# Writing out the batch loop of the attention and the token-pair loop of the feed-forward part of a transformer block

## Chip, cores and metric

The kernel runs on one core of one Trainium2 chip. The metric is the device time of one execution in microseconds (us). TensorE's clock has two levels, 1.2 and 2.4 GHz; the profile gives the granted one as a share, 1.00 or 0.50.

## What is computed

One transformer block with modulated layer norms, on x of 4 batches x 1024 tokens x 512, 16 heads of 32. Cut to its core:

```python
mod = (_silu(L0_c) @ L0_wmod).reshape(L0_c.shape[0], 6, 1, -1)
sa, ca, ga, sb, cb, gb = (mod[:, 0], mod[:, 1], mod[:, 2], mod[:, 3], mod[:, 4], mod[:, 5])
ga = (2 * (ga >= 0) - 1) * jnp.maximum(jnp.abs(ga), 0.25)      # gb likewise
h = _layernorm(x, axis=-1) * (1 + ca) + sa
x = x + ga * _L0_attn_ref(h, Wq, Wk, Wv, Wo)    # rotary q and k, causal softmax attention
h = _layernorm(x, axis=-1) * (1 + cb) + sb
x = x + gb * _L0_ffn_ref(h, w_gate_up, w_down)  # (silu(gate) * up) @ w_down.T, 2048 wide
```

## The kernel before

The program has four parts, one after the other: `project` (layer norm, q, k and v, in tiles of 512 tokens), `attend`, `merge` (output projection, residual, second layer norm) and `mlp`. Each opens a block in which the five engines have programs of their own: PE (TensorE), DVE (VectorE), ACT (ScalarE), POOL (GpSimd) and SP, which issues DMAs. They are kept in step by counting semaphores. Nothing is scheduled: each engine does its instructions in the order in which the code writes them, and every order is written by hand. Operands of matmuls are split into a high and a low part (names that end in h and l), and most products are three matmuls.

**Attention.** `attend` walks over 4 batches (b) and, in each, over 4 groups (g) of 4 heads. One call of an engine's `group(b, g, first, last)` is that engine's share of one group: PE multiplies keys by queries (`attend_trans`, line 952), ACT takes exponentials (`attend_probs`, line 1109), POOL masks and adds, PE multiplies by the values (line 968) and by ones for the row sums (line 984). Among these, PE and DVE already make the row maxima of the following group (`attend_score`, lines 116, 122 and 131). A group's end on DVE is marked by two additions (line 1041). SP loads q, k and v of group g of the next batch as soon as those of this batch have been used (`stage`, line 907 on), about 3.5 MB for a group, so these transfers run just after every group's end.

**The batch loop.** The helper `batches(engine, group)`, lines 873 to 881, makes the sequence of groups for one engine. Batch 0 is written out with `first` set and batch 3 with `last` set. Batches 1 and 2 are one body of instructions in a loop of the engine's own sequencer (`engine.Fori(1, B - 1)`), which runs twice. So each engine has one jump back, from the end of batch 1 to the start of batch 2. In the body, b lives in a register: the values that semaphores are compared with, and the addresses of transfers, are computed by register instructions, in both rounds. In batches 0 and 3 they are constants.

**Feed-forward part.** `mlp` walks over 4 pairs of token tiles (b, 1024 tokens each). For each of 16 slices j of the hidden width it makes seven products on half-size operands (`feed.product`, line 1662, 42 matmuls for a slice), and then, j by j, the down projection (`project_down`, line 1795, 24 matmuls for a slice): 1056 matmuls of 512 columns for a pair. ACT and POOL split operands into high and low parts (`feed_w..h` line 1563, `feed_w..l` line 1569, `mlp_wd..h` and `mlp_wd..l` lines 1851 and 1958, `mlp_hid..h` line 1845); DVE sums weights (`mlp_sums`, lines 1534 to 1539) and gates. Near the end of a pair the weights of the next pair's first slices are split in the same way, for every pair but the last.

**The pair loop.** `pairs(engine, pair)`, lines 1716 to 1721, is built as `batches` is: pair 0 and pair 3 are written out, pairs 1 and 2 are a loop body that runs twice, with one jump back for each engine.

`project` has a loop of its own (line 715 and others), which the change leaves.

Of the kernel before, what the change touches and what calls it, by code (L numbers as in the profile page):

```python
# [25 lines left out]
B, S, D = 4, 1024, 512  # L26
# [10 lines left out]
NG = H // HG  # L37
# [722 lines left out]
def attend(nc, top, to_come, x, woT, gates, q_d, k_d, v_d, ctx_d):  # L760
# [62 lines left out]
    with ExitStack() as ctx:  # L823
# [48 lines left out]

        def batches(engine, group):

            for g in range(NG):
                group(0, g, True, False)
            with engine.Fori(1, B - 1) as b:
                for g in range(NG):
                    group(b, g, False, False)
            for g in range(NG):  # L880
                group(B - 1, g, False, True)

        block = ctx.enter_context(nc.Block())

# [1 line left out]
        def _(sp):  # L886
# [43 lines left out]
            for g in range(2, NG):  # L930
                stage(0, g)
            sp.wait_ge(top.v_stored, top.V_STORED)
            batches(sp, group)
            store(B - 1, NG - 1, 1)
            sp.wait_ge(x_in, 2 * DMA)
# [5 lines left out]
        def _(pe):  # L941
# [74 lines left out]
            for i in range(HG):  # L1016
                scores(0, 0, 0, i)
            batches(pe, group)

            pe.wait_ge(side_lo_done, 2)  # L1020
# [7 lines left out]
        def _(dve):  # L1028
# [32 lines left out]
            def group(b, g, first, last):  # L1061
# [17 lines left out]
                if last and g >= NG - 2:  # L1079
                    for item in (0,) if g == NG - 2 else range(1, len(to_split)):  # L1080
                        (hi, lo), unsplit = to_split[item]
                        dve.wait_ge(side_hi_done, (item + 1) * KT)
                        nc.vector.tensor_tensor(lo[:], unsplit[:], raw(hi[:]), ALU.subtract).then_inc(side_lo_done, 1)

            batches(dve, group)
            for piece in range(3):
                reciprocal(B - 1, NG - 1, 1, piece)
# [586 lines left out]
def mlp(nc, banks, feed, w_downT, gates, x1_d, out):  # L1674
# [4 lines left out]
    with ExitStack() as ctx:  # L1679
# [35 lines left out]

        def pairs(engine, pair):

            pair(0, True, False)
            with engine.Fori(1, B - 1) as b:
                pair(b, False, False)  # L1720
            pair(B - 1, False, True)

        @block.sync
        def _(sp):
# [14 lines left out]
            def pair(b, first, last):  # L1739
# [27 lines left out]
                if not last:  # L1767
                    for n in range(2, 4):
                        feed.load_weights(sp, b + 1, n, False)

            pairs(sp, pair)
            for s in range(SUBS):
                store(B - 1, s)
# [3 lines left out]
        def _(pe):  # L1777
# [22 lines left out]
            def pair(b, first, last):  # L1800
# [10 lines left out]
                for j in range(1, NJ):  # L1811
                    project_down(b, j, range(SUBS), first)

            pairs(pe, pair)

        @block.scalar
        def _(act):
# [35 lines left out]
            def pair(b, first, last):  # L1853
# [22 lines left out]
                for j in range(1, NJ):  # L1876
# [3 lines left out]
                    if not last:  # L1880
                        for k, n in steps(SPLIT, j):
                            feed.rows_hi(act, b + 1, n, None, False, k)
                        for n, group in SPLIT_WEIGHTS.get(j, ()):
                            feed.weight_hi(act, b + 1, n, group, sums[:], False)

            pairs(act, pair)

        @block.vector
# [156 lines left out]
```

## Time and profile before

| | |
|---|---|
| device time, median of 3 runs (lowest, highest) | 2065.03 us (2061.34, 2068.54) |
| profiled execution: its own time | 2065.6 us |
| its span, first to last instruction | 2063.8 us |
| mean granted clock of TensorE | 0.989 |
| busy PE / DVE / ACT / POOL | 1998.5 / 1230.0 / 954.1 / 1049.0 us |

The profile shows one execution, taken by the hardware. "Busy" counts work alone; register, branch and semaphore instructions are done by an engine's sequencer ahead of the work and stand in the views with a q behind the engine's name. PEld is TensorE's loading of weights, issued by the same sequencer as its matmuls. "Idle before <- X" names what ended an idle time; "issue" says that the profile shows nothing that was waited for. Matmuls overlap, so a matmul's own duration is longer than the distance from one start to the next.

### The profile page before, as it was taken

How to read it: one execution, taken by the hardware profiler on the slowest of the kernel's cores; microseconds unless marked ns; L12 is line 12 of the kernel's file. 1: busy time of each engine (PE TensorE's matmuls, PEld its weight loads, DVE VectorE, ACT ScalarE, POOL GpSimd, SP SyncE). 2: the span in 40 equal slices, each digit the busy share in tenths (PEclk: the TensorE clock that was granted, in tenths of full speed). 3: DMA queues.
4: the chain of work that ended last, by engine and by line, in shares of the span. 5: the costliest groups of instructions: out<-in, count | busy, mean ns of one | idle time of the engine just before them, and what ended most of it. 6: DMA issues, size and time to landing. Idle time of an engine off the chain costs nothing. (4 is left out here: it accounts for less than half of the span.)

```text
span 2063.8 us, 31635 instructions
## 1 busy us (share of the span) xinstructions
PE 1998.5 (97%) x10676; PEld 1464.0 (71%) x10676; DVE 1230.0 (60%) x1907; ACT 954.1 (46%) x1770; POOL 1049.0 (51%) x768
## 2 busy tenths in 40 slices
PE   7999998999998999999988999999999999999998
PEld 6788875455554555554776888888888888888886
DVE  7675765777775777774663555545555546545522
ACT  3222214556554556566555554354533554445522
POOL 4675653334433354354685456744476445654524
PEclk9999999999998999999999999999999999999999
DMA  8545559455355344411663212412133221422113
GB/s 298 206 176 199 176 172 235 94 131 117 84 122 122 76 95 94 124 53 62 247 243 102 77 41 82 133 62 77 52 89 112 81 58 54 134 82 67 42 46 107
DMA packets 166761, 238.64 MB, mean 116 GB/s; under 512 B 8624, under 2 KB 100048, under 8 KB 162768
## 3 DMA queue, kind: packets, MB, share of 16 engines
q1 hardware_dynamic: 161264, 229.27, 37.9%
q10 hardware_dynamic: 5344, 7.37, 1.1%
q8 instruction: 91, 1.49, 0.3%
q14 instruction: 62, 0.51, 0.1%
HBM read 162.67 MB, written 73.42 MB: 114 GB/s over the span
## 5 line engine op out<-in xcount | busy, mean ns | idle before, releaser
L1109 ACT ACTIVATE attend_probs<-attend_trans 128x512 f32<-128x512 f32 (+3 forms) x768 | 336.2, 492 | 270.8 <-PE attend_trans L952 267.8
L131 DVE TENSOR_REDUCE top_maxima<-attend_score 128x1 f32<-128x384 f32 (+3 forms) x330 | 197.0, 633 | 102.4 <-PE attend_score L122 102.2
L1151 POOL TENSOR_SCALAR_AFFINE_SELECT attend_probs<-attend_probs 128x512 f32<-128x512 f32 x128 | 81.3, 635 | 278.0 <-ACT attend_probs L1109 277.9
L131 DVE TENSOR_REDUCE top_first<-attend_score 128x1 f32<-128x512 f32 x240 | 155.6, 685 | 36.2 <-PE attend_score L116 35.4
L968 PE MATMUL attend_acc<-attend_probs,attend_vs 128*32 128x512 f32 (+3 forms) x1536 | 165.2, 502 | 1.1 <-POOL attend_probs L1151 0.7
L1662 PE MATMUL mlp_banks<-feed_rows_h,feed_w1h 128*128 128x512 f32 x448 | 138.4, 390 | 5.0 <-PEq L1196 2.4
L1569 POOL TENSOR_TENSOR feed_w1l<-mlp_sums,feed_w1h 128x768 fp32r<-128x768 f32 (+1 forms) x62 | 81.7, 1318 | 120.7 <-ACT feed_w1h L1563 120.7
L1569 POOL TENSOR_TENSOR feed_w0l<-mlp_sums,feed_w0h 128x768 fp32r<-128x768 f32 (+1 forms) x62 | 80.1, 1291 | 123.3 <-ACT feed_w0h L1563 123.3
L1662 PE MATMUL mlp_banks<-feed_rows_h,feed_w0h 128*128 128x512 f32 x448 | 138.8, 391 | 2.6 <-ACT mlp_hidden L1671 1.4
L1662 PE MATMUL mlp_banks<-feed_rows_l,feed_w1h 128*128 128x512 f32 x448 | 138.4, 390 | 0.0
L1662 PE MATMUL mlp_banks<-feed_rows_h,feed_w1l 128*128 128x512 f32 x448 | 138.3, 390 | 0.0
L1662 PE MATMUL mlp_banks<-feed_rows_l,feed_w0h 128*128 128x512 f32 x448 | 138.3, 390 | 0.0
L1662 PE MATMUL mlp_banks<-feed_rows_h,feed_w0l 128*128 128x512 f32 x448 | 137.8, 389 | 0.0
L1172 POOL TENSOR_TENSOR top_v_out<-attend_probs 128x2048 f32<-128x2048 f32 x16 | 73.5, 4593 | 96.6 <-ACT attend_probs L1109 96.6
L1897 DVE TENSOR_TENSOR mlp_third<-mlp_banks,mlp_third 128x512 f32<-128x512 f32 x64 | 44.2, 691 | 121.7 <-ACT mlp_third L1671 121.7
L1820 ACT ACTIVATE mlp_hidden<-mlp_hidden 128x512 f32<-128x512 f32 x64 | 40.4, 632 | 134.9 <-DVE mlp_hidden L1893 134.9
L469 POOL TENSOR_TENSOR project_r_lo<-project_r,project_r_hi 128x1024 fp32r<-128x1024 f32 x32 | 78.9, 2465 | 44.4 <-ACT project_r_hi L510 44.4
L1662 PEld LDWEIGHTS mlp_banks<-feed_rows_h,feed_w1h 128*128 128x128 f32 x448 | 83.8, 188 | 23.2 <-issue 4.8
L1795 PE MATMUL mlp_banks<-mlp_wd1h,mlp_hid1h 128*128 128x512 f32 x256 | 99.9, 390 | 0.3 <-POOL mlp_wd1l L1958 0.3
L1795 PE MATMUL mlp_banks<-mlp_wd1l,mlp_hid1h 128*128 128x512 f32 x256 | 99.6, 389 | 0.0
L1795 PE MATMUL mlp_banks<-mlp_wd1h,mlp_hid1l 128*128 128x512 f32 x256 | 99.6, 389 | 0.0
L1795 PE MATMUL mlp_banks<-mlp_wd0h,mlp_hid0h 128*128 128x512 f32 x256 | 99.6, 389 | 0.0
(234 smaller groups left out, 4976.3 us busy)
## 6 DMA issues: line engine op xcount, KB each, us to landing
feed_raw<-w_guT SPq DMA_DIRECT2D x62, 512.0 KB, 4.3
mlp_wd_raw<-w_downT SPq DMA_DIRECT2D x64, 256.0 KB, 2.7
project_xt<-x SPq DMA_DIRECT2D x8, 1024.0 KB, 6.6
q_hi<-project_r_hi SPq DMA_DIRECT2D x16, 512.0 KB, 2.8
q_lo<-project_r_lo SPq DMA_DIRECT2D x16, 512.0 KB, 3.7
k_hi<-project_r_hi SPq DMA_DIRECT2D x16, 512.0 KB, 2.8
k_lo<-project_r_lo SPq DMA_DIRECT2D x16, 512.0 KB, 3.7
v<-top_v_out SPq DMA_DIRECT2D x32, 256.0 KB, 3.8
```

Source lines behind the costliest of these rows:

```text
L131: self.nc.vector.reduce_max(to, scored, AX.X).then_inc(self.unit_read, 1)
L469: nc.gpsimd.tensor_tensor(r_lo[n % 2][:], r[n % 2][:], raw(r_hi[n % 2][:]), ALU.subtract).then_inc(r_lo_done, 1)
L968: last = nc.tensor.matmul(acc[i * DK:(i + 1) * DK, 0, off:], vs[g][:, j, i * DK:(i + 1) * DK], probs[s % BUFS][:, i, off:], start=j == 0, ...
L1109: nc.scalar.activation(probs[s % BUFS][:, i, off:], trans[:, (s * HG + i) % RING, off:], ACT.Exp, scale=SCALE).then_inc(exp_done, 1)
L1151: nc.gpsimd.affine_select(block_, block_, [[0, HG], [1, P]], ALU.is_ge, 0.0, base=0, channel_multiplier=-1).then_inc(masked, 1)
L1172: nc.gpsimd.tensor_tensor(total[:], so_far[:], probs[s % BUFS][:], ALU.add).then_inc(added, 1)
L1569: self.nc.gpsimd.tensor_tensor(lo, source, raw(hi), ALU.subtract).then_inc(self.w_lo_done, 1)
L1662: last = self.nc.tensor.matmul(banks[:, j % 2 * 3 + bank], self.w[j % 2][ws][:, w_at, k], self.rows[hs][:, rows_at, k], start=which in (1, ...
L1795: last = nc.tensor.matmul(banks[:, s], hid_s[j % 2][hs][:, s // SUB, s % SUB * P:(s % SUB + 1) * P], wd[j % 2][ws][:], start=j == 0 and on ...
L1820: nc.scalar.activation(hidden[:, j, 0], hidden[:, j, 0], ACT.Silu).then_inc(silu1_done, 1)
L1897: nc.vector.tensor_tensor(third[:, j % 2], banks[:, j % 2 * 3 + 2], third[:, j % 2], ALU.add).then_inc(up2, 1)
```

## The change

Both helpers lose the loop: all four batches and all four pairs are written out, with b a constant everywhere. The calls, their order and their `first` and `last` flags are the same.

```diff
 def batches(engine, group):

-            for g in range(NG):
-                group(0, g, True, False)
-            with engine.Fori(1, B - 1) as b:
+            for b in range(B):
                 for g in range(NG):
-                    group(b, g, False, False)
-            for g in range(NG):
-                group(B - 1, g, False, True)
+                    group(b, g, b == 0, b == B - 1)
...
 def pairs(engine, pair):

-            pair(0, True, False)
-            with engine.Fori(1, B - 1) as b:
-                pair(b, False, False)
-            pair(B - 1, False, True)
+            for b in range(B):
+                pair(b, b == 0, b == B - 1)
```

Every line behind the first helper moves up by 4, behind the second by 6. On each engine two of the three COMPARE_AND_BRANCH instructions go (that of `project` stays), and nearly all register instructions: PE's program has 430 REGISTER_ALU before and 11 now.

PE at the end of the loop body of the attention, before (names are outputs <- inputs; "waits" lists the semaphores that are waited for between the row above and this one, the last of them by the instruction itself):

```order
L968 MATMUL attend_acc<-attend_probs,attend_vs 32x128 x3
L984 MATMUL attend_acc<-top_v_out,attend_ones 32x512 [waits attend_late_added]
L984 MATMUL attend_acc<-top_v_out,attend_ones 32x512 x3
L984 MATMUL attend_acc<-attend_probs,attend_ones 32x128 x4
L877 REGISTER_ALU
L877 COMPARE_AND_BRANCH
```

The branch leads back, once, to the top of the body, before:

```order
L877 ISA
L952 MATMUL attend_trans<-top_q,top_k 128x384 [waits attend_exp_done]
L1008 ISA
L113 ISA [waits top_second_staged]
L116 MATMUL attend_score<-second_k,second_q 128x128 [waits top_unit_read]
L116 MATMUL attend_score<-second_k,second_q 128x128 x3
L122 MATMUL attend_score<-top_mask_r,top_ident_r 128x512
L951 REGISTER_ALU
```

PE at the border between batches 1 and 2, now:

```order
L964 MATMUL attend_acc<-attend_probs,attend_vs 32x128 x3
L980 MATMUL attend_acc<-top_v_out,attend_ones 32x512 [waits attend_late_added]
L980 MATMUL attend_acc<-top_v_out,attend_ones 32x512 x3
L980 MATMUL attend_acc<-attend_probs,attend_ones 32x128 x4
L948 MATMUL attend_trans<-top_q,top_k 128x384 [waits attend_exp_done]
L116 MATMUL attend_score<-second_k,second_q 128x128 [waits top_unit_read,top_second_staged]
L116 MATMUL attend_score<-second_k,second_q 128x128 x3
L122 MATMUL attend_score<-top_mask_r,top_ident_r 128x512
```

The matmuls stand in the same order; the branch and the register instructions (ISA is several of them in one) are gone.

ACT in the down projection of a pair in the loop, where the next pair's first weights are split, before:

```order
L1851 ACTIVATE mlp_wd0h<-mlp_wd_raw 128x512 [waits mlp_down,mlp_wd_in0]
L1524 ISA
L1559 REGISTER_ALU [waits feed_w_in0]
L1563 ACTIVATE feed_w0h<-feed_raw 128x512 [waits feed_product]
L1554 ISA [waits feed_w_in0]
L1563 ACTIVATE feed_w0h<-mlp_sums 128x768 [waits feed_product,feed_summed]
L1844 REGISTER_ALU [waits mlp_hid2,mlp_hid1]
L1845 ACTIVATE mlp_hid1h<-mlp_hidden 128x1024 [waits mlp_down]
```

The same place of pairs 1 and 2 now, which reads as that of pair 0 did already:

```order
L1845 ACTIVATE mlp_wd0h<-mlp_wd_raw 128x512 [waits mlp_down,mlp_wd_in0]
L1559 ACTIVATE feed_w0h<-feed_raw 128x512 [waits feed_product,feed_w_in0]
L1559 ACTIVATE feed_w0h<-mlp_sums 128x768 [waits feed_product,feed_summed,feed_w_in0]
L1839 ACTIVATE mlp_hid1h<-mlp_hidden 128x1024 [waits mlp_down,mlp_hid2,mlp_hid1]
```

The work is in the same order. What an instruction waits for by itself has changed: of the second split, `feed_summed` before and `feed_w_in0` now, with `feed_summed` in a separate semaphore instruction ahead of it.

## Rows read from the trace of the kernel before

**Rows 1.** Busy time by stretch (--windows): attention, one row a group, cut at line 1041.
```profile
core 0: us, PE busy (x) PEld busy (x) DVE busy (x) ACT busy (x) POOL busy (x), PEclk, DMA share, GB/s
444.80:484.00 39.20, 39.20 (x283) 21.26 (x279) 29.32 (x50) 22.82 (x54) 16.75 (x12) 1.00 0.48 109
484.00:523.40 39.40, 39.40 (x287) 21.24 (x279) 29.43 (x50) 23.04 (x54) 16.75 (x12) 1.00 0.48 109
...
601.80:641.10 39.30, 39.30 (x287) 21.25 (x279) 29.44 (x50) 22.81 (x53) 16.74 (x12) 1.00 0.48 109
641.10:697.50 56.40, 48.16 (x287) 25.92 (x279) 30.32 (x51) 23.39 (x53) 16.74 (x12) 0.79 0.35 77
...
776.00:815.30 39.30, 39.30 (x287) 21.25 (x279) 29.43 (x51) 22.80 (x53) 16.75 (x12) 1.00 0.48 109
815.30:854.40 39.10, 39.10 (x283) 21.22 (x279) 29.36 (x51) 22.62 (x53) 16.75 (x12) 1.00 0.48 109
854.40:893.90 39.50, 39.23 (x283) 21.24 (x279) 29.38 (x50) 22.86 (x54) 16.81 (x12) 1.00 0.20 69
```

**Rows 2.** Timeline of PE, batch 1 to 2: start us, us, work, [idle before <-what ended it].
```profile
647.64 0.40 PE L984 MATMUL attend_acc<-attend_probs,attend_ones 128*32 128x128 f32 x8
651.70 0.44 PE L952 MATMUL attend_trans<-top_q,top_k 98*128 98x384 f32 x1 [3.66 <-issue]
...
654.66 0.41 PE L122 MATMUL attend_score<-top_mask_r,top_ident_r 128*128 128x256 f32 x1
659.66 0.70 PE L952 MATMUL attend_trans<-top_q,top_k 98*128 98x384 f32 x2 [4.58 <-issue]
```

**Rows 3.** Lines 877 and 1719 (--source): sequencer instructions, xcount, ns min/median/max, first and last start.
```profile
L877 PEldq COMPARE_BRANCH  x2: 83/2438/4794, 646.7 to 820.9; - x2
...
L1719 PEldq COMPARE_BRANCH  x2: 79/2194/4310, 1571.3 to 1811.7; - x2
```

**Rows 4.** Busy time by stretch: the long group of rows 1 in three pieces.
```profile
641.10:652.40 11.30, 7.64 (x71) 3.26 (x64) 4.55 (x6) 5.15 (x14) 3.14 (x4) 1.00 0.28 63
652.40:676.30 23.90, 19.32 (x74) 11.13 (x73) 10.15 (x17) 4.80 (x14) 3.14 (x4) 0.50 0.66 143
676.30:697.50 21.20, 21.20 (x145) 11.53 (x144) 15.62 (x29) 13.45 (x27) 10.46 (x4) 1.00 0.03 10
```

**Rows 5.** Timeline of PE, batch 2 to 3, where the loop is left.
```profile
821.80 0.40 PE L984 MATMUL attend_acc<-attend_probs,attend_ones 128*32 128x128 f32 x8
822.13 0.44 PE L952 MATMUL attend_trans<-top_q,top_k 98*128 98x384 f32 x1
```

**Rows 6.** Busy time by stretch: feed-forward pairs 1, 2 and 3.
```profile
1335.60:1576.00 240.40, 239.85 (x1058) 198.03 (x1056) 126.58 (x178) 111.52 (x188) 135.84 (x102) 1.00 0.26 82
1576.00:1815.50 239.50, 239.47 (x1056) 198.07 (x1057) 124.83 (x176) 111.50 (x188) 133.47 (x100) 1.00 0.26 80
1815.50:2055.00 239.50, 239.50 (x1058) 198.22 (x1056) 100.56 (x161) 99.08 (x168) 102.79 (x81) 1.00 0.21 63
```

**Rows 7.** Timeline of PE, pair 1 to 2.
```profile
1575.07 0.39 PE L1795 MATMUL mlp_banks<-mlp_wd1h,mlp_hid1l 128*128 128x512 f32 x1
1576.03 0.73 PE L1662 MATMUL mlp_banks<-feed_rows_h,feed_w0h 128*128 128x512 f32 x2 [0.58 <-DVE mlp_hidden L1924]
```

**Rows 8.** Timeline of ACT, the same split in pair 0 and in pair 1.
```profile
1314.21 0.85 ACT L1563 ACTIVATE feed_w0h<-mlp_sums 128x768 fp32r<-128x768 f32 x1 [3.77 <-issue]
...
1553.69 0.85 ACT L1563 ACTIVATE feed_w0h<-mlp_sums 128x768 fp32r<-128x768 f32 x1 [3.44 <-DVE mlp_sums L1537]
```

**Rows 9.** Timeline of DVE, the sum that this split waits for, pairs 0 and 1.
```profile
1313.43 0.41 DVE L1537 TENSOR_TENSOR mlp_sums<-mlp_sums,feed_raw 128x256 f32<-128x256 f32 x1
...
1553.24 0.41 DVE L1537 TENSOR_TENSOR mlp_sums<-mlp_sums,feed_raw 128x256 f32<-128x256 f32 x1
```

**Rows 10.** Timeline of PE, the matmul that comes late behind it, pairs 0 and 1.
```profile
1318.70 0.39 PE L1795 MATMUL mlp_banks<-mlp_wd0h,mlp_hid0l 128*128 128x512 f32 x1
1319.36 0.47 PE L1795 MATMUL mlp_banks<-mlp_wd1h,mlp_hid1h 128*128 128x512 f32 x1 [0.27 <-POOL mlp_wd1l L1958]
...
1558.59 0.39 PE L1795 MATMUL mlp_banks<-mlp_wd0h,mlp_hid0l 128*128 128x512 f32 x1
1558.84 0.47 PE L1795 MATMUL mlp_banks<-mlp_wd1h,mlp_hid1h 128*128 128x512 f32 x1
```

## Prediction

> **What bounds the kernel now.** I began with the busy times of the page: PE works for 1998.5 of 2063.8 us, every other engine for 60% or less. So an edit that leaves the matmuls as they are can only give back time in which PE stands still or runs slowly, 65 us of standing and whatever a lower clock costs. The question is how much of that lies at the two jumps back that the change takes out.
>
> Second, the stretches by group of the attention [rows 1]. The row to see is the fifth one. Groups take 39.1 to 39.5 us, in written-out batches (first, sixth and seventh row, 444.8, 815.3 and 854.4 us) and in the loop alike, and one group, the first of batch 2, takes 56.4 us with the same 287 matmuls and a mean clock of 0.79. That group begins at the jump back.
>
> Third, PE's own timeline there [rows 2]. After the last matmul of batch 1 PE stands still for 3.66 us, works for 3.4 us (651.70 to 654.66 + 0.41), stands still for another 4.58 us, and both idle times end in "issue": no semaphore explains them. The sequencer's row for the loop's line gives the reason for the first [rows 3]: the branch that is taken, at 646.7 us, lasts 4794 ns, the one that falls through, at 820.9 us, 83 ns. The second idle time follows on the first instructions of the body, with nothing waited for either; I read it as the sequencer still being short of instructions, which no row says outright. Fourth, the clock [rows 4]: from 652.4 to 676.3 us it is 0.50, that is 1.2 in place of 2.4 GHz, after PE had stood still. The group's loss is thus 56.4 - 39.3 = 17.1 us: 3.66 + 4.58 = 8.24 us of standing, and the other 8.9 us is work at half clock (PE is busy for 19.3 of those 23.9 us; at twice the pace that would save at most 9.7).
>
> Where the loop is left, at 821.8 us, the next matmul starts 0.33 us after the one before and no idle time is shown [rows 5]. The same transfers run at both places: 3.5 MB of q, k and v of the next batch. Only the taken branch differs.
>
> Fifth, the feed-forward pairs [rows 6]: 240.4, 239.5 and 239.5 us, PE busy for nearly all of it. The 0.9 us more of pair 1 lie at its end, where the jump is [rows 7].
>
> **The change, part by part.**
>
> *The jump of the attention* goes, on all engines. PE's part is the 17.1 us above, which lies on PE, the bound, and so on the path. The other engines' jumps lie inside it: their work waits for PE's matmuls there. The group should then cost what its neighbours cost, 39.1 to 39.5 us, so the gain is 16.9 to 17.3; I take 17.1.
>
> *The jump of the feed-forward part*: from 1575.07 to 1576.03 us the starts of two matmuls lie 0.96 us apart [rows 7], where 1056 matmuls in 239.5 us make 0.23 us. That is 0.73 us, and with the 0.9 us between the pairs of rows 6 as the other reading, I take 0.85 us off. It is small because PE's sequencer meets this branch at 1571.3 us, where it lasts 4310 ns [rows 3], while matmuls already issued run until 1575.46 us [rows 7] and cover most of it.
>
> *Register instructions* go, about 420 on PE, two rounds each. They cost nothing now: groups with them and without them take the same 39.3 us [rows 1], and pair 2, with them, takes the 239.5 us of pair 3, without [rows 6]. The cover is PE's queue of issued work and, on the others, their idle time. SP's DMAs stay the same in number and order; what it saves is register work ahead of transfers that are issued a whole batch early.
>
> *Waits against constants* come into batches 1 and 2 and pairs 1 and 2. This is the one part that adds something. In pair 0, written out, ACT's split of summed weights starts at 1314.21 us, 0.37 us after the sum it needs (1313.43 + 0.41); in pair 1, in the loop, at 1553.69 us, 0.04 us after (1553.24 + 0.41) [rows 8, 9]. In pair 0 the wait for the sum sits in a semaphore instruction of its own ahead of the work. Queued behind this split on ACT are a down weight and a hidden split, on POOL the low parts, and PE waits for the last: the two starts are 0.66 us apart in pair 0 and 0.25 in pair 1 [rows 10]. Pairs 1 and 2 get pair 0's order of waits, so I add 2 x 0.41 = 0.82 us. In the attention the written-out groups show no such loss: 39.2 against 39.3 us. I take nothing there, with the bounds that the outermost rows give for the 7 groups besides the long one: the fastest written-out group 0.2 us under 39.3 (gain 1.4), the slowest 0.2 over (loss 1.4).
>
> *Longer code* has to be fetched once more or not at all: the instructions executed become fewer. Written-out stretches show no idle time like that of rows 2 in any of the rows cited, so I put it at nothing; if the fetching did not keep up, the price would be one standing of 3.66 to 4.58 us each time.
>
> **The sum**: 17.1 + 0.85 - 0.82 = 17.1 us. Against the profiled execution that is 2065.6 - 17.1 = 2048.5 us; the median of the runs lies 0.57 us lower, so 2065.0 - 17.1 = **2047.9 us**.
>
> One rule speaks against most of this gain. The Trainium skill, Advanced Engine Details and Errata, Control Flow Timing, prices a compare-and-branch at some 108 ns. By that figure the two jumps would be worth an estimated 0.2 us together, not 18. The branch that falls through agrees with it (83 ns), the one that jumps does not (4794 ns) [rows 3], and I go by the row.
>
> **The rivals.**
>
> *Half of the stall stays.* The second standing (4.58 us) and the half clock after it could come from the transfers of that stretch, which crowd the fetching of instructions, not from the jump. Then only the first standing goes: 2065.0 - 3.7 = 2061.4 us. For it: the DMA share is 0.66 in that piece [rows 4]. Against it: the same transfers run at the border of rows 5 and in the other groups of rows 1, which lose nothing. Chance 0.04.
>
> *The jump is not the cause*, and the long group has another reason that the written-out code keeps, such as a wait between batches 1 and 2. The branches' own time is then all that goes, less than 0.2 us, and the waits cost 0.8: 2065.7 us. The figure of the skill's page named above would give this. Against it: no idle time of rows 2 names a semaphore, and batch 2 to 3 passes without any [rows 5]. Chance 0.03.
>
> *Slower: waits against constants reach PE in every step.* Mechanism: on ACT each wait that decides moves out of the work instruction into one ahead of it, and the work starts 0.33 us later [rows 8, 9]. If that reached PE as in rows 10, with 0.41 us, in all 16 slices of products and 16 of the down projection of pairs 1 and 2, it would cost 64 x 0.41 = 26 us: 2065.0 - 18.0 + 26.2 = 2073.2 us. It turns the sign from 44 of the 64 steps on. Against it: pair 3 is written out and takes 239.5 us like pair 2 [rows 6], so there not one step shows it; what remains is the splitting for the next pair, once a pair. Chance 0.03.
>
> **How the numbers follow.** The forecast has a chance of 0.90. Its own spread: the three runs lie 3.7 us below and 3.5 above their median, the waits and groups can move it by 1.4 us each way, and the delays of rows 8 to 10 can fail to come (0.8 less) or come twice (0.8 more). Together about 2042.5 to 2053.5 us, which leaves out the rivals, 1 in 10, and a little of the forecast. A measurement of this kernel can tell about 0.3%, 6.2 us, from no change: faster is below 2058.8 us, the forecast, 0.90; the first two rivals lie within, 0.07; the third lies above, 0.03.
>
> **What would show it.** Right: no idle time of microseconds ending in "issue" on PE between batches 1 and 2, a granted clock of 1.00 there, a first group of batch 2 of 39.1 to 39.5 us; pairs 1 and 2 at about 239.9 us, with no idle PE between them and one start about 0.66 us late in each down projection. PE's busy time should fall by about 9 us, the share of half clock, and its idle time by about 9. Wrong: a first group of batch 2 above 41 us, half clock in the middle of the attention, other groups above 39.6 us, or pairs 1 and 2 above 241 us.

## The result and the profile after

The changed kernel takes 2050.8 us (median of 7 runs, 2049.11 to 2055.0). The kernel before, run beside it, takes 2068.54 (7 runs, 2061.34 to 2069.52). The ratio is 0.9937 [0.992, 0.9954], so the change makes the kernel faster, by 13 us of 2065 (9.5 to 16.5). This ratio is not the quotient of the two medians, which lie 17.7 us apart, because four of these seven runs of the kernel before took 2068.5 us or more; in the later sets below, its medians are 2062.7 to 2063.64. The forecast was 17.1 us, a ratio of 0.9917: the right sign and the right place, and a gain that is too large. The profiled execution after took 2050.14 us, its span is 2048.4.

The groups of the attention after, busy time by stretch, cut at the same additions of DVE as [rows 1]; the second row is the first group of batch 2, the last row the last group of batch 3:

```profile
core 0: us, PE busy (x) PEld busy (x) DVE busy (x) ACT busy (x) POOL busy (x), PEclk, DMA share, GB/s
601.10:640.40 39.30, 39.30 (x283) 21.25 (x279) 29.43 (x51) 22.94 (x54) 16.75 (x12) 1.00 0.48 108
640.40:679.60 39.20, 39.20 (x283) 21.22 (x279) 29.35 (x50) 22.86 (x54) 16.77 (x12) 1.00 0.48 109
679.60:718.90 39.30, 39.30 (x283) 21.23 (x279) 29.45 (x51) 22.96 (x54) 16.78 (x12) 1.00 0.49 109
...
915.10:948.20 33.10, 31.47 (x212) 11.35 (x208) 8.36 (x10) 24.66 (x59) 18.61 (x12) 0.95 0.24 82
```

The group that took 56.4 us (the fourth row shown in [rows 1], which the prediction calls the fifth) takes what its neighbours take, at a granted clock of 1.00. PE's timeline at the border of batches 1 and 2 answers to [rows 2]:

```profile
647.02 0.40 PE L980 MATMUL attend_acc<-attend_probs,attend_ones 128*32 128x128 f32 x8
647.36 0.44 PE L948 MATMUL attend_trans<-top_q,top_k 98*128 98x384 f32 x1
```

No idle time, 0.34 us from start to start, as where the loop used to be left [rows 5]. In the feed-forward part, pairs 1, 2 and 3 by stretch answer to [rows 6]:

```profile
1320.80:1560.50 239.70, 239.70 (x1058) 198.10 (x1057) 125.56 (x177) 110.51 (x188) 134.72 (x101) 1.00 0.26 81
1560.50:1800.10 239.60, 239.60 (x1057) 198.04 (x1056) 125.53 (x177) 110.49 (x188) 134.54 (x101) 1.00 0.26 81
1800.10:2039.50 239.40, 239.40 (x1058) 198.20 (x1056) 100.34 (x161) 99.06 (x168) 102.80 (x81) 1.00 0.21 63
```

and the border of pairs 1 and 2 to [rows 7]:

```profile
1560.45 0.39 PE L1789 MATMUL mlp_banks<-mlp_wd1h,mlp_hid1l 128*128 128x512 f32 x1
1560.68 0.62 PE L1658 MATMUL mlp_banks<-feed_rows_h,feed_w0h 128*128 128x512 f32 x2
```

0.23 us from start to start where it was 0.96. ACT's split and the sum that it waits for, in pairs 0 and 1, answer to [rows 8, 9] (timelines of ACT and of DVE):

```profile
1299.43 0.85 ACT L1559 ACTIVATE feed_w0h<-mlp_sums 128x768 fp32r<-128x768 f32 x1 [3.50 <-issue]
...
1539.07 0.85 ACT L1559 ACTIVATE feed_w0h<-mlp_sums 128x768 fp32r<-128x768 f32 x1 [3.49 <-issue]
```

```profile
1298.93 0.41 DVE L1533 TENSOR_TENSOR mlp_sums<-mlp_sums,feed_raw 128x256 f32<-128x256 f32 x1
...
1538.58 0.41 DVE L1533 TENSOR_TENSOR mlp_sums<-mlp_sums,feed_raw 128x256 f32<-128x256 f32 x1
```

In pair 1 the split follows its sum by 0.08 us (before 0.04), but in pair 0, whose code was written out all along, by 0.09, and there it was 0.37. PE's late matmul in the down projection, pairs 0 and 1, answers to [rows 10]:

```profile
1304.20 0.39 PE L1789 MATMUL mlp_banks<-mlp_wd0h,mlp_hid0l 128*128 128x512 f32 x1
1304.58 0.47 PE L1789 MATMUL mlp_banks<-mlp_wd1h,mlp_hid1h 128*128 128x512 f32 x1
...
1543.85 0.39 PE L1789 MATMUL mlp_banks<-mlp_wd0h,mlp_hid0l 128*128 128x512 f32 x1
1544.22 0.47 PE L1789 MATMUL mlp_banks<-mlp_wd1h,mlp_hid1h 128*128 128x512 f32 x1
```

0.38 and 0.37 us from start to start: in pair 1 that is 0.12 more than before (0.25), in pair 0 0.28 less (0.66).

One thing is worse. The last group of the attention, the last row of the first view above, takes 33.1 us; the same piece before took 31.7. In pieces, after:

```profile
915.10:925.30 10.20, 9.34 (x80) 3.85 (x72) 8.36 (x10) 8.01 (x22) 5.43 (x5) 1.00 0.21 57
925.30:928.70 3.40, 3.40 (x18) 0.70 (x10) 0.00 (x0) 0.70 (x3) 0.92 (x2) 0.51 1.06 401
928.70:948.20 19.50, 18.74 (x126) 6.80 (x126) 0.00 (x0) 15.95 (x35) 12.25 (x6) 1.00 0.11 39
```

and before:

```profile
933.10:964.80 31.70, 30.07 (x212) 11.10 (x208) 8.46 (x11) 24.78 (x59) 18.60 (x12) 1.00 0.24 85
```

PE runs for 3.4 us at half clock; shortly ahead of it PE had waited 0.86 us for ACT. The stretch from the attention to the first down projection is longer too. Before, and then after:

```profile
964.80:1245.30 280.50, 262.33 (x1234) 213.34 (x1227) 158.93 (x261) 147.47 (x234) 160.64 (x140) 0.99 0.40 138
```

```profile
948.20:1230.80 282.60, 262.71 (x1234) 213.23 (x1227) 157.86 (x261) 147.38 (x234) 160.67 (x140) 0.99 0.40 137
```

Here the clock is the same and PE works only 0.4 us longer; the rest of the 2.1 us is standing. So the spans' difference, 2063.8 - 2048.4 = 15.4 us, is made of about 17.1 at the long group, 0.9 in the feed-forward pairs and 0.9 in the other groups and ahead of them, less 1.5 in the last group and 2.1 behind it. PE's busy time fell by 5.3 us (1998.5 to 1993.2), not by 9: it fell by 9.0 in the long group (48.16 to 39.20), and rose by 1.4 in the last group, by 0.4 behind it and by 1.7 ahead of the first group, where this execution ran another 3.4 us at half clock (from 304 us on).

### The profile page after: what moved, and what is told of

Its sections match the earlier page's. It is cut to its first block and busy times, and to the rows that moved or that the text cites. A ratio compares the mean times of both kernels' runs of the same rounds, so it can differ in the third digit from the quotient of the medians.

```text
span 2048.4 us, 28967 instructions
## 1 busy us (share of the span) xinstructions
PE 1993.2 (97%) x10676; PEld 1460.7 (71%) x10676; DVE 1227.6 (60%) x1907; ACT 952.3 (46%) x1770; POOL 1049.5 (51%) x768
## 5 line engine op out<-in xcount | busy, mean ns | idle before, releaser
L1789 PE MATMUL mlp_banks<-mlp_wd0h,mlp_hid0l 128*128 128x512 f32 x256 | 99.6, 389 | 0.0
```

Source lines behind the costliest of these rows:

```text
L1789: last = nc.tensor.matmul(banks[:, s], hid_s[j % 2][hs][:, s // SUB, s % SUB * P:(s % SUB + 1) * P], wd[j % 2][ws][:], start=j == 0 and on ...
```

## The experiments

Ratios are to the kernel before on the same chip, whose medians were 2063.64, 2062.7 and 2063.24 us in the three sets. For "group" read the first group of batch 2, from the addition of DVE that closes the group ahead of it to its own.

### The two parts alone

The kernel before as it is, once more, with no edit:

> The kernel before, unchanged, once more. Both theories expect a ratio of 1.000 to itself, and what is asked is how wide its interval is and what a second profile shows: the first group of batch 2 long again (56 us, two idle stretches of 3.7 and 4.6 us ending in issue, a half clock of some 24 us), the other groups at 39.1 to 39.5 us. Theory A (the part of the forecast gain that is missing was lost by chance, to short spells of half clock that fall differently in the last group of the attention, in the merge and at the start of the feed-forward part) expects these parts to differ by 1 to 3 us between the two profiles of this one program. Theory B (the written-out code itself made these parts slower) expects them to agree within 0.3 us.

2062.26 us (12 runs, 2059.47 to 2069.52), 0.9988 [0.9974, 1.0001]. The profile is what mattered: the same program has a group of 49.9 us here, not of 56.4. PE's timeline at the jump:

```profile
650.74 0.43 PE L952 MATMUL attend_trans<-top_q,top_k 98*128 98x384 f32 x1 [2.82 <-issue]
...
658.69 0.70 PE L952 MATMUL attend_trans<-top_q,top_k 98*128 98x384 f32 x2 [5.44 <-issue]
```

and, by stretch, its group and the part of it at half clock:

```profile
640.50:690.40 49.90, 41.63 (x283) 22.36 (x282) 29.59 (x50) 23.16 (x53) 16.72 (x13) 0.90 0.40 87
...
652.50:662.74 10.24, 4.80 (x20) 2.71 (x19) 2.61 (x5) 1.76 (x5) 0.64 (x1) 0.50 0.99 210
```

PE stands still for 2.82 + 5.44 = 8.26 us, as in [rows 2] (8.24). But the half clock ends after 10.2 us, most of which PE stands still in, instead of 23.9 [rows 4]. The loss is 49.9 - 39.3 = 10.6 us, not 17.1, and the part of it that is work at half clock is about 2.4 us, not 8.9.

Only the attention written out (against the kernel before):

```diff
 def batches(engine, group):
-            for g in range(NG):
-                group(0, g, True, False)
-            with engine.Fori(1, B - 1) as b:
+            for b in range(B):
                 for g in range(NG):
-                    group(b, g, False, False)
-            for g in range(NG):
-                group(B - 1, g, False, True)
+                    group(b, g, b == 0, b == B - 1)
```

> Only the batch loop of the attention is written out, the pair loop stays. Jump theory: the first group of batch 2 takes 39.3 us, the span falls by 17 us less up to 3 us of chance in the parts behind, ratio 0.992 to 0.9935; between pairs 1 and 2 the idle PE of 0.6 us stays. If the register work were the cost instead, each of the 8 groups of batches 1 and 2 would give back about 2 us, and no group stands out.

2050.77 us, 0.9927 [0.9909, 0.9946]; group 39.28 us. Nearly the whole gain. The gap between pairs 1 and 2 stays, as PE's timeline shows:

```profile
1560.91 0.39 PE L1791 MATMUL mlp_banks<-mlp_wd1h,mlp_hid1l 128*128 128x512 f32 x1
1561.99 0.72 PE L1658 MATMUL mlp_banks<-feed_rows_h,feed_w0h 128*128 128x512 f32 x2 [0.69 <-DVE mlp_hidden L1920]
```

Only the pairs written out:

```diff
 def pairs(engine, pair):
-            pair(0, True, False)
-            with engine.Fori(1, B - 1) as b:
-                pair(b, False, False)
-            pair(B - 1, False, True)
+            for b in range(B):
+                pair(b, b == 0, b == B - 1)
```

> Only the pair loop is written out, the batch loop of the attention stays. Jump theory: the long group of 56 us stays, PE's starts between pairs 1 and 2 come 0.23 us apart in place of 0.96, and the time is the same within 1 us: ratio 0.999 to 1.001. The late start in each down projection is 0.57 us apart (as in the changed kernel) in place of 0.44.

2060.93 us (12 runs), 0.9984 [0.9968, 1.0]; the gap between the pairs is gone, and a long group stays, of 49.87 us and not 56. The ratio is near that of the kernel before to itself (0.9988), so the size of this part is read from the traces alone. The two starts at the border are 0.23 us apart here, and 0.96, 0.79 and 0.62 us in the three profiles of the kernel before: 0.4 to 0.7 us at the jump.

### The jump, or what else a loop brings

Against the changed kernel, batches 1 and 2 and pairs 1 and 2 each in a loop of one round, which has a loop's branch but never jumps back:

```diff
 def batches(engine, group):
-            for b in range(B):
-                for g in range(NG):
-                    group(b, g, b == 0, b == B - 1)
+            for g in range(NG):
+                group(0, g, True, False)
+            for only in range(1, B - 1):
+                with engine.Fori(only, only + 1) as b:
+                    for g in range(NG):
+                        group(b, g, False, False)
+            for g in range(NG):
+                group(B - 1, g, False, True)
...
 def pairs(engine, pair):
...
```

(the same in the pairs)

> Each loop of two rounds is replaced by two loops of one round: every batch and pair has its own code and no branch jumps back, but batches and pairs 1 and 2 keep their register instructions and waits against registers. Jump theory: as fast as the changed kernel, the first group of batch 2 at 39.3 us, ratio 0.992 to 0.9935. Register theory (the gain comes from constants in place of registers): as slow as the kernel before, ratio 0.999 to 1.001. If two thirds of the gain were the jump, 0.995.

2049.77 us, 0.9923 [0.9904, 0.9941]; group 39.26 us. All of the gain, and no jump back. But the register instructions did not stay as expected. On the line where PE waits ahead of the products of keys and queries, the kernel before does register work (first row, line 951), and this version has semaphore instructions alone (second row, line 952); of the loop only a counter and a branch that falls through are left (third row):

```profile
L951 PEldq ALU_OP  x288: 32/32/36, 490.2 to 819.3; - x144
```

```profile
L952 PEldq EVENT_SEMAPHORE  x16: 51/51/169, 324.9 to 919.5; - x16
L878 PEldq COMPARE_BRANCH  x2: 67/67/67, 647.6 to 804.6; - x2
```

So this version by itself doesn't tell the jump from the register work and the waits against registers; it shows that a loop's own counter and branch cost nothing while nothing jumps back. The kernel before tells them apart: its register work runs through all eight groups of batches 1 and 2 (490.2 to 819.3 us), and the seven of them that don't follow a jump back take 39.2 to 39.4 us, as the written-out groups do.

A jump back of a short body, on every engine, at the same border, in the changed kernel:

```diff
+        jumped = sem("jumped")
...
             for b in range(B):
+                if b == 2:
+                    with engine.Fori(0, 2):
+                        engine.sem_inc(jumped, 1)
                 for g in range(NG):
```

> The changed kernel with one more loop on every engine, ahead of batch 2: two rounds of a single semaphore increment, so that each engine jumps back once, over two instructions. Theory of distance (what costs is that the code at the target has to be fetched again): PE's branch lasts 0.1 to 0.3 us, the first group of batch 2 takes 39.3 to 39.6 us, ratio 0.992 to 0.9945. Theory of the jump itself (every taken branch empties what was fetched ahead): 4 to 5 us in the branch and a group of 49 to 56 us, ratio 0.997 to 1.000.

2047.22 us, 0.9922 [0.99, 0.9943]; group 39.26 us. The row of PE's sequencer for that line:

```profile
L878 PEldq COMPARE_BRANCH  x2: 76/145/214, 647.2 to 647.8; - x2
```

The jump takes 214 ns, the fall-through 76, where the long jump took 4794 [rows 3]. So it isn't a jump as such but a jump over a long body.

How long is long? Behind the work of the changed kernel, loops of two rounds of semaphore increments were put, with next to no register work in them; the total time (4076.55 us) says nothing:

```diff
             pairs(pe, pair)
+            for n, body in enumerate((600, 1500, 1900, 2600)):
+                with pe.Fori(0, 2):
+                    for _ in range(body):
+                        pe.sem_inc(step[n % 2], 1)
...
             pairs(act, pair)
+            for n, body in enumerate((100, 200, 300, 480)):
+                with act.Fori(0, 2):
+                    for _ in range(body):
+                        act.sem_inc(step[2], 1)
```

> The changed kernel with dead work behind it: after its last matmul PE runs four loops of two rounds over 600, 1500, 1900 and 2600 semaphore increments, ACT after its last instruction four over 100, 200, 300 and 480. No transfers of size run then. Theory of distance: the jump back costs next to nothing while the body is short and microseconds once it is long; from the kernel before, PE's limit lies between the 650 instructions of the first part's loop (251 ns) and the 2300 of the pair loop (4310 ns), that of the other engines between the 203 of POOL's pair loop (next instruction after 0.25 us) and the 334 of DVE's (2.4 us). So on PE 0.1 to 0.3 us for 600, 2 us or more for 2600; on ACT next to nothing for 100 and 200, 1 us or more for 480. If the length of the body does not matter, all are alike. The time as a whole says nothing.

The rows of PE's branches (bodies of 600; of 1500; of 1900 and 2600 with the fall-through of the third between them) and of ACT's around its longest jump:

```profile
L1811 PEldq COMPARE_BRANCH  x1: 216/216/216, 2130.3 to 2130.3; - x1
...
L1811 PEldq COMPARE_BRANCH  x2: 76/144/212, 2453.1 to 2682.7; - x2
...
L1811 PEldq COMPARE_BRANCH  x3: 79/3339/3368, 2975.2 to 3671.2; - x3
...
L1887 ACTq COMPARE_BRANCH  x1: 45/45/45, 2149.5 to 2149.5; - x1
L1887 ACTq EVENT_SEMAPHORE  x1: 17/17/17, 2152.0 to 2152.0; - x1
```

PE's jump takes 216 and 212 ns over bodies of 600 and 1500 instructions and 3.34 to 3.37 us over 1900 and 2600. On ACT the branch itself always looks short (45 ns); what shows the price is the start of the next instruction, 2.5 us later over a body of 480 and 0.25 to 0.27 us later over 100, 200 and 300. So the price is one step, not a slope, and PE's bodies (some 2600 instructions in the attention and 2270 in a pair, counted in the trace) lie beyond it. The Trainium skill, Runtime: NRT & Kernel Launch, Instruction fetch mechanics, says that a taken branch to a target outside of the window of instructions held at that moment has to fetch the target before execution can go on. The traces agree with a stall of that kind: 76 to 83 ns when falling through, 3.3 to 4.8 us when jumping back over a long body; no row shows the fetch itself. The same section of the Trainium skill gives TensorE's instruction memory as 128 KiB, 2048 instructions; here a body of 1900 already pays and one of 1500 does not, and the measurement decides.

The loop over row tiles in `project` written out too, on top of the change (one of five like loops):

```diff
-            with pe.Fori(1, NT // 2 - 1) as i:
+            for i in range(1, NT // 2 - 1):
```

> The changed kernel with the loop of the first part (two rounds of two tiles on PE, DVE and ACT, three on POOL and SP) written out as well, so that no engine jumps back anywhere. Its jump on PE spans some 650 instructions and lasted 251 ns in the kernel before, against 83 ns for a branch that falls through. Theory of distance: nothing to gain, same time as the changed kernel within 1 us, ratio 0.992 to 0.9945. Theory of the jump itself: 4 us or more still lie there, ratio 0.990 or less.

2048.79 us, 0.9927 [0.991, 0.9944], and the changed kernel in the same set:

> The changed kernel, unchanged, once more, for a second profile and a narrower ratio. The gain depends on how long the half clock after the jump lasts in the kernel before (10.2 us in two of three profiles with the jump, 23.9 in the one that the forecast used): ratio 0.992 to 0.9945. All groups of batches 1 and 2 at 39.2 to 39.3 us. If the short spells of half clock behind the attention fall by chance (theory A), the last group takes 31.6 us or 33.2 us and the merge and the start of the feed-forward part differ by 1 to 2 us from the first profile; if the written-out code causes them (theory B), both profiles agree within 0.3 us.

2049.62 us, 0.9931 [0.9914, 0.9948]; group 39.24 us. The first figure of the gain holds, and the two kernels can't be told apart: PE's body there has about 660 instructions and its jump takes 251 ns. In all, writing out the last loop is worth nothing that a measurement shows.

### Why PE stands still twice, and whose jump counts

In the kernel before, the transfers for the last group of batches 2 and 3, which run around the borders, cut to 8 columns, so these groups work on what lay in the buffers:

```diff
+            def stage_little(b, g):
+                for dst, src, order in ((qs[g], q_d, (0, 0, 1)), (ks[g], k_d, (0, 1, 0))):
+                    for term, part in enumerate(order):
+                        sp.dma_start(raw(dst[term * DK:(term + 1) * DK, 0, 0:8]), src[part][0:DK, 0:8]
+                                     ).then_inc(staged[g], DMA)
+                sp.dma_start(vs[g][:, 0, 0:8], v_d[0:P, 0:8]).then_inc(vs_staged[g], DMA)
...
-                    stage(b + 1, g)
+                    (stage_little if g == NG - 1 and not first else stage)(b + 1, g)
```

> The kernel before, with the transfers at the jump made small: in the loop, the q, k and v of group 3 of the next batch are replaced by a few hundred bytes each, so that group 3 of batches 2 and 3 works on values that are not its own. If the transfers crowd the fetching of instructions, PE's branch falls from 4 to 5 us to under 2.5 us, and the second idle stretch from 4.6 to 5.4 us to under 2.5 us, and the group from 50 or 56 us to under 45 us. If the fetching takes as long by itself, both stretches stay within 0.5 us of what they were.

2059.79 us in one run; group 45.97. PE's timeline at the jump:

```profile
652.54 0.44 PE L959 MATMUL attend_trans<-top_q,top_k 98*128 98x384 f32 x1 [2.85 <-issue]
...
656.09 0.70 PE L959 MATMUL attend_trans<-top_q,top_k 98*128 98x384 f32 x2 [1.09 <-issue]
```

and the group by stretch:

```profile
643.00:689.00 46.00, 42.05 (x283) 22.79 (x279) 29.82 (x50) 23.18 (x52) 16.74 (x12) 0.93 0.05 15
```

With a DMA share of 0.05 in place of 0.35 to 0.40 the first standing is what it was (2.85 us) and PE's branch still lasts 3982 ns, against the expectation that it would fall under 2.5 us; the second standing falls from between 4.6 and 6.2 us to 1.09. So the first is the price of the jump by itself, and the second, 14 matmuls on, is made long by the transfers that run at the same time. Without the jump neither is there. That the second is a second fetch of instructions is a reading that no row shows; in the loops of increments above, beside no transfers of size, each jump has one standing only.

Then the engines apart. In the changed kernel, the attention loops again on PE alone:

```diff
 def batches(engine, group):
+            if engine.engine != mybir.EngineType.PE:
+                for b in range(B):
+                    for g in range(NG):
+                        group(b, g, b == 0, b == B - 1)
+                return
...
+            with engine.Fori(1, B - 1) as b:
...
```

> The opposite: in the attention only PE keeps the loop, the other four engines are written out. If PE's jump carries the cost, the first group of batch 2 is long as before, 49 to 57 us, with two idle stretches on PE ending in issue. If the other engines' jumps carried part of it, 42 to 48 us.

2059.59 us in one run; group 50.15, as long as in the shorter profile with all engines looping. PE's timeline:

```profile
651.85 0.44 PE L957 MATMUL attend_trans<-top_q,top_k 98*128 98x384 f32 x1 [2.95 <-issue]
660.11 0.70 PE L957 MATMUL attend_trans<-top_q,top_k 98*128 98x384 f32 x2 [5.73 <-issue]
```

And the reverse, PE written out and all others looping:

```diff
-            if engine.engine != mybir.EngineType.PE:
+            if engine.engine == mybir.EngineType.PE:
```

(against the edit just above)

> The changed kernel, but in the attention only PE's batches are written out: DVE, ACT, POOL and SP keep the loop and jump back once. If PE's jump alone carries the cost, the first group of batch 2 takes 39.3 us and the ratio is 0.992 to 0.9945. If the jumps of ACT and DVE count as well (in the kernel before ACT's sequencer is silent for 2.9 us after its branch, DVE's for 2.8), PE waits for ACT's exponentials or DVE's maxima there: an idle time of PE of 1 to 3 us that names ACT or DVE, a group of 40.5 to 43 us.

2057.53 us (10 runs), 0.9972 [0.9962, 0.9982]; group 42.94. Timelines of ACT and then of PE:

```profile
651.80 2.34 ACT L1114 ACTIVATE attend_probs<-attend_trans 128x384 f32<-128x384 f32 x6 [2.04 <-issue]
658.67 1.08 ACT L1114 ACTIVATE attend_probs<-attend_trans 128x256 f32<-128x256 f32 x4 [4.53 <-issue]
```

```profile
652.35 0.77 PE L957 MATMUL attend_trans<-top_q,top_k 98*128 98x384 f32 x2 [1.60 <-ACT attend_probs L1114]
```

ACT stands still twice in its own turn, and PE now waits for it. The group is 3.7 us longer than its neighbours. So PE's jump alone makes a loss as large as that of the kernel before in its shorter profile, and the others' jumps are hidden behind it; with PE's gone and theirs kept, ACT's costs 3.7 us. The ratio is worse by more than that (0.9972 against 0.9931 of the changed kernel): of the 7.6 us between the profiled spans (2056.4 and 2048.8) the group has 3.7, the stretch from the attention to the down projection 2.8 (285.4 against 282.6), where profiles of one and the same program differ by as much (280.5 to 284.1 us for the kernel before), and the rest is spread.

The kernel before for a third time, with no edit:

> The kernel before, a third profile, for the length of the half clock after the jump: 23.9 us in the first and 10.2 in the second, with groups of 56.4 and 49.9 us. A third length, or one of the two again, is expected; the two idle stretches should add up to 7.9 to 8.3 us as in the three profiles so far.

2067.28 us in this one run. By stretch its group is

```profile
643.30:699.70 56.40, 47.35 (x287) 25.38 (x279) 30.16 (x50) 23.33 (x53) 16.76 (x12) 0.79 0.35 77
```

the first profile's length again. PE's timeline at the jump:

```profile
653.00 0.43 PE L952 MATMUL attend_trans<-top_q,top_k 98*128 98x384 f32 x1 [2.84 <-issue]
...
662.00 0.70 PE L952 MATMUL attend_trans<-top_q,top_k 98*128 98x384 f32 x2 [6.21 <-issue]
```

The standing is 2.84 + 6.21 = 9.05 us, above the 7.9 to 8.3 that were expected, and the half clock lasts 23.9. So the loss comes in two sizes. The profiled executions with 49.9 and 56.4 us in this group lie 3.2 to 4.9 us apart in span (2060.6 against 2063.8 and 2065.5), in the direction of the 6.5 us between the groups but smaller. The timed runs of the kernel before spread over 2059 to 2073; those of the changed kernel, without the jump, spread too (2047.7 to 2055.0), so that the two sizes make this spread isn't shown.

## Why the prediction was right or wrong

**The first term of the sum, the attention's jump at 17.1 us, was mis-sized.** Its mechanism is shown: the jump on PE does it (PE alone looping loses 10.9 us; with a jump over two instructions the group takes 39.26), not the register instructions or the waits against registers (the other seven groups of the loop have them and lose nothing), and without it the group costs 39.23 us, within the forecast 39.1 to 39.5. But 17.1 us is one execution's loss, and another of the same program loses 10.6. The standing is alike in both (8.24 and 8.26 us); what the term had wrong is the work at half clock, 8.9 us in the one and about 2.4 in the other, since the half clock behind the standing ends after 23.9 us or after 10.2. Why it ends so differently isn't shown. The sum took the profiled execution for the typical one, and the range put 3.7 and 3.5 us around the runs' median without asking whether this very term was the part that moved. Of the five profiles in which PE jumps back there beside the full transfers, two have a group of 56.4 us and three one of about 50. Medians of the kernel before of 2062.7 to 2063.6 us and of the changed one near 2049.6 make 13 to 14 us, and the first comparison's interval, 9.5 to 16.5, ends just below the forecast. The two profiles laid side by side above show the whole 17.1 only because the one before is the very profile that the term was read from.

**"I read it as the sequencer still being short of instructions"** (the second standing) is shown by no row; what is shown is that this standing comes with the jump and goes with it. The rival *half of the stall stays* named the transfers, and with few transfers this standing does shrink to 1.09 us. The conclusion of that rival fell all the same: with no jump the second standing is gone too. The rival *the jump is not the cause* fell with the changed kernel itself: the written-out group takes 39.2 us.

**"The other engines' jumps lie inside it"** is right while PE jumps too. With PE's gone, those of the others cost 3.7 us, through ACT; the change takes out all of them, so the sum did not need it.

**The feed-forward jump**: forecast 0.85 us, measured 0.96 - 0.23 = 0.73 at the border, and 0.60 by the length of pair 1 from start to start (240.25 to 239.65), in which the later matmul of the next paragraph lies too. About right for this execution; the other profiles with this jump have 0.56, 0.39 and 0.85 us at the border, and the version with few transfers has none, so this term too differs from one execution to the next.

**Waits against constants**: forecast a loss of 0.82 us. Pairs 1 and 2 start one matmul about 0.13 us later each, 0.26 in all, and pair 2 is no longer for it (239.65 us from start to start in both kernels). I had laid pair 0's whole 0.66 us at its waits, but 0.28 of its 0.37 us on ACT went away in the changed kernel. In the profiles, pair 0's split comes 0.36 us after its sum in the six of kernels whose ACT loops in the attention (three of the kernel before, the versions with the pairs alone, with few transfers and with PE written out), and 0.08 us after it in the seven whose ACT is written out there or loops for one round. In the one-round and the short-jump version one such 0.36 us shows up at another split (at 1909.36 and at 1834.3 us). It may go with where ACT's code lies ahead of it; what it is stays open. The rival *waits reach PE in every step* fell: pairs 1 to 3 take 239.7, 239.6 and 239.4 us.

**Longer code at nothing**: right in what it says of fetching, as no written-out border stands still. But not foreseen was the last group at 33.2 in place of 31.7 us (between the first additions), by a short half clock. It comes in the changed kernel in both its profiles, and in four others (attention alone, short jump, few transfers, PE written out), never in the three profiles of the kernel before, nor with the pairs alone, loops of one round, `project` written out or PE alone looping. It repeats within 0.03 us for one program, and loops stand on both sides of the line, so neither chance of an execution nor the written-out code as such explains it. Its cause is open. The 2.1 us behind it are of another kind: the kernel before itself takes 280.5 us there in one profile and 284.1 in another, so they aren't shown to belong to the change.

## What to carry to other kernels

Read how long a branch lasts where it is taken, and when the next instruction behind it starts, since ACT's branch looks short either way: a loop over a long body (here 1900 instructions or more on PE, 480 on ACT) pays microseconds at its jump back, on the engine that is the bound and, once that is cured, on the next one; loops of short bodies pay 0.2 to 0.3 us and can stay. Where the clock drops behind a stall, what it costs can vary from one execution to the next, so take its size from several profiles of the kernel before and let the range reach over all of them. A wait's price read at one place of a program can be something else that happens to lie there: read it at several before multiplying it. And see in the trace that a version kept what it was meant to keep: the loops of one round had lost the register work that they were to test.

## What the runs showed of the hardware

- A jump back on PE takes 0.21 us over a body of 600 or 1500 instructions and 3.3 to 4.8 us over 1900 or more; on ACT the next instruction starts 0.25 us later over 300 and 2.5 us over 480. Nothing between these bodies was tried on the two engines.
- Behind such a jump PE stands still a second time, 14 matmuls later, and other transfers lengthen it: 1.09 us at a DMA share of 0.05, 4.6 to 6.2 us beside the full ones.
- Around and behind 8.2 to 9.1 us of standing with a little work between, TensorE's clock is half (1.2 GHz) for 10.2 or 23.9 us, in the same program; with the 3.9 us of standing of the version with few transfers, for 6.8 us, and with the 1.6 us of the version with PE written out, for 3.4.
